# Edge rows in 4 KB pieces, fewer transfers, and source indices for seven pairs at a time in a graph layer

## The diff under test

Each partition now holds 32 consecutive edges of a pair (4 KB) where it held 16 of each block (twice 2 KB). Loads of edges, first rows and mask take three lanes in one transfer and the fourth in another; the store takes all four. The indices of seven pairs are loaded together into one of two halves, the first fourteen pairs' in the set-up. GpSimd waits for indices once in seven pairs, and SyncE loads the next at the fifth pair of seven, once the gathers of the seventh have landed. The scans keep their blocks; the transposes work on a half h of the 32 edges, across both blocks.

```diff
-        src_ix = sb("src_ix", [P, AHEAD, 2, GATHERS], U32)
+        src_ix = sb("src_ix", [P, 2, AHEAD, 2, GATHERS], U32)
-        def row_view(t, a, start):
-            return bass.AP(t.tensor, start * F, [[R * F, LANES], [2 * BLK * F, PAIRS], [BLK * F, 2], [1, R * F]])
+        def row_view(t, a0, a1):
+            return bass.AP(t.tensor, STARTS[a0] * F, [[STEP * F, a1 - a0], [2 * R * F, LANES], [2 * BLK * F, PAIRS], [1, 2 * R * F]])
+        lanes_of = [(0, A - 1), (A - 1, A)]
+        def of_half(t, h):
+            return by_rows(t.rearrange("p g e -> p (g e)"), 2 * R)[:, h * R:(h + 1) * R, :]
...
             def load_edges(j, slot):
-                for a in range(A):
-                    sp.dma_start(ea_rows[chunk(a), slot:slot + 1], ea_view[a][:, bass.ds(j, 1)]).then_inc(ea_loaded[slot], D)
+                for v, lanes in enumerate(lanes_of):
+                    sp.dma_start(ea_rows[chunks(*lanes), slot:slot + 1], ea_view[v][:, :, bass.ds(j, 1)]).then_inc(ea_loaded[slot], D)
...
-                for a in range(A):
-                    sp.dma_start(max_view[a][:, bass.ds(j, 1)], max_rows[chunk(a), slot:slot + 1]).then_inc(max_stored[slot], D)
+                sp.dma_start(max_view[:, :, bass.ds(j, 1)], max_rows[:, slot:slot + 1]).then_inc(max_stored[slot], D)
...
-                if indices:
+                if indices and k % AHEAD == IX_AT:
+                    half = k // AHEAD
                     for g in range(2):
-                        sp.wait_ge(src_gathered[k % AHEAD][g], turn * (2 * D * GATHERS) + (k // AHEAD + 1) * (D * GATHERS))
+                        sp.wait_ge(src_gathered[AHEAD - 1][g], turn * (2 * D * GATHERS) + (half + 1) * (D * GATHERS))
                         sp.sem_inc(loads_begun, 1)
-                    load_indices(j + AHEAD, k % AHEAD)
+                    load_indices(j + (2 * AHEAD - IX_AT), half, ix_loaded[half])
...
-            def gather_pair(slot, turn, chunks_before=None):
-                pool.wait_ge(ix_loaded[slot], (A * D) * turn + (0 if slot < EARLY else A * D))
-                pool.sem_inc(gathers_begun, 1)
+            def gather_pair(half, slot, chunks_before):
+                for b in range(BURSTS):
+                    pool.wait_ge(onehot_used, chunks_before + b)
+                    pool.sem_inc(gathers_begun, 1)
+                    gather_burst(half, slot, b)
+
+            def gather_turn(turn, half, loads):
+                pool.wait_ge(ix_loaded[half], loads * (A * D))
+                pool.sem_inc(gathers_begun, 1)
+                for slot in range(AHEAD):
+                    pool.wait_ge(src_turned, turn * (2 * AHEAD) + (slot * 2 + 2 - 2 * AHEAD))
+                    pool.sem_inc(gathers_begun, 1)
+                    gather_pair(half, slot, turn * (AHEAD * CHUNKS) + (slot + 2 - AHEAD) * CHUNKS)
...
-                for g in range(2):
-                    V.transpose(by_rows(ea_t[:, slot, g, :], R), ea_in[:, slot, g, :, :]).then_inc(ea_turned, 1)
+                for h in range(2):
+                    V.transpose(of_half(ea_t[:, slot, :, :], h), ea_in[:, slot, h, :, :]).then_inc(ea_turned, 1)
...
                 for g in range(2):
-                    wait(dve, max_turned, j * 2 + (g - 1))
                     wait(dve, max_scanned, j * 2 + g)
                     V.tensor_tensor_scan(max_t[:, g, :], ...).then_inc(max_scanned, 1)
-                    dve.wait_ge(max_scanned, j * 2 + (g + 1))
-                    V.transpose(max_out[:, slot, g, :, :], by_rows(max_t[:, g, :], R)).then_inc(max_turned, 1)
+                dve.wait_ge(max_scanned, j * 2 + 2)
+                for h in range(2):
+                    V.transpose(max_out[:, slot, h, :, :], of_half(max_t[:, :, :], h)).then_inc(max_turned, 1)
```

More of the change, by code:

```diff
@@ L25 @@
 EARLY = 6
+IX_AT = 4
+TURNS = PAIRS // AHEAD
 LEN = 2 * PAIRS * BLK
@@ L30 @@
 assert all(0 < s < LEN for s in STEPS)
+STEP = STEPS[0]
+assert STARTS[:-1] == [a * STEP for a in range(A - 1)]
+LOADS = 2
 PICKS = 4
@@ L221, in build @@
         ps_rows = [[bank(f"ps_rows{g}{h}") for h in range(SIDES)] for g in range(2)]
-        ps_first = ps_hid[2:4]
+        ps_first = ps_layers[:, 2:4, :]
         ps_v = ps_hid[0:2]
@@ L253, in build @@
         ea_loaded, first_loaded = by_slot("ea_loaded"), by_slot("first_loaded")
-        ix_loaded = [sem(f"ix_loaded{s}") for s in range(AHEAD)]
+        ix_loaded = by_slot("ix_loaded")
         mask_loaded, picks_loaded, max_stored = by_slot("mask_loaded"), by_slot("picks_loaded"), by_slot("max_stored")
@@ L271, in chunk, with chunks @@
             return slice(a * LANES, (a + 1) * LANES)
-        def row_view(t, a, start):
-            return bass.AP(t.tensor, start * F, [[R * F, LANES], [2 * BLK * F, PAIRS], [BLK * F, 2], [1, R * F]])
[L277 to L281, removed]
+        def row_view(t, a0, a1):
+            return bass.AP(t.tensor, STARTS[a0] * F, [[STEP * F, a1 - a0], [2 * R * F, LANES], [2 * BLK * F, PAIRS], [1, 2 * R * F]])
+        def chunks(a0, a1):
+            return slice(a0 * LANES, a1 * LANES)
+        lanes_of = [(0, A - 1), (A - 1, A)]
+        ea_view = [row_view(edge_attr, a0, a1) for a0, a1 in lanes_of]
+        first_view = [row_view(first_rows, a0, a1) for a0, a1 in lanes_of]
+        max_view = bass.AP(run_max.tensor, 0, [[LEN * F, A], [2 * R * F, LANES], [2 * BLK * F, PAIRS], [1, 2 * R * F]])
+        ix_view = [bass.AP(src.tensor, STARTS[a], [[GATHERS, LANES], [BLK, 2 * PAIRS], [1, GATHERS]]).bitcast(U32) for a in range(A)]
+        mask_view = [bass.AP(mask_dram.tensor, STARTS[a0], [[STEP, a1 - a0], [0, LANES], [2 * BLK, PAIRS], [1, 2 * BLK]]) for a0, a1 in lanes_of]
         picks_view = bass.AP(picks_dram.tensor, 0, [[0, P], [4 * WIDE, PAIRS], [1, 4 * WIDE]])
-        ea_rows = rows_in[:, 0]
-        first_rows_in = rows_in[:, 1]
-        max_rows = rows_in[:, 2]
+        ea_rows, first_rows_in, max_rows = (rows_in[:, n].rearrange("p s h c -> p s (h c)") for n in range(3))
         mask_rows_in = mask_in[:, :, :, :].rearrange("p s g e -> p s (g e)")
@@ L313, in all_stored @@
             for s in range(2):
-                eng.wait_ge(max_stored[s], A * D * (PAIRS // 2))
+                eng.wait_ge(max_stored[s], D * (PAIRS // 2))
         block_ = ctx.enter_context(nc.Block())
@@ L325, in clear, with load_indices @@
                     sp.dma_start(cleared[z], zeros[:, :]).then_inc(rows_cleared[z % CLEARS_IN_FLIGHT], D)
-            def load_indices(j, slot):
+            def load_indices(j, half, loaded):
                 for a in range(A):
-                    sp.dma_start(src_ix[chunk(a), slot:slot + 1], ix_view[a][:, bass.ds(j, 1)]).then_inc(ix_loaded[slot], D)
+                    sp.dma_start(src_ix[chunk(a), half, :, :, :].rearrange("l s g r -> l (s g) r"),
+                                 ix_view[a][:, bass.ds(j * 2, 2 * AHEAD)]).then_inc(loaded, D)
             def load_edges(j, slot):
-                for a in range(A):
-                    sp.dma_start(ea_rows[chunk(a), slot:slot + 1], ea_view[a][:, bass.ds(j, 1)]).then_inc(ea_loaded[slot], D)
+                for v, lanes in enumerate(lanes_of):
+                    sp.dma_start(ea_rows[chunks(*lanes), slot:slot + 1], ea_view[v][:, :, bass.ds(j, 1)]).then_inc(ea_loaded[slot], D)
             def load_first(j, slot):
-                for a in range(A):
-                    sp.dma_start(first_rows_in[chunk(a), slot:slot + 1], first_view[a][:, bass.ds(j, 1)]).then_inc(first_loaded[slot], D)
+                for v, lanes in enumerate(lanes_of):
+                    sp.dma_start(first_rows_in[chunks(*lanes), slot:slot + 1], first_view[v][:, :, bass.ds(j, 1)]).then_inc(first_loaded[slot], D)
             def load_mask(j, slot):
-                for a in range(A):
-                    sp.dma_start(mask_rows_in[chunk(a), slot:slot + 1], mask_view[a][:, bass.ds(j, 1)]).then_inc(mask_loaded[slot], D)
+                for v, lanes in enumerate(lanes_of):
+                    sp.dma_start(mask_rows_in[chunks(*lanes), slot:slot + 1], mask_view[v][:, :, bass.ds(j, 1)]).then_inc(mask_loaded[slot], D)
             def load_picks(j, slot):
                 sp.dma_start(picks_in[:, slot:slot + 1], picks_view[:, bass.ds(j, 1)]).then_inc(picks_loaded[slot], D)
-            for a in range(A):
-                sp.dma_start(src_ix[chunk(a), 0:EARLY], ix_view[a][:, 0:EARLY]).then_inc(early_ix_loaded, D)
+            load_indices(0, 0, early_ix_loaded)
             sp.dma_start(x_sb[0:PIECE], x_rows[0:PIECE]).then_inc(x_loaded, D)
@@ L380, in _ @@
             clear(60, ZDMAS)
-            for j in range(EARLY, AHEAD):
-                load_indices(j, j)
+            load_indices(AHEAD, 1, ix_loaded[1])
             all_cleared(sp)
@@ L431, in feed @@
                 store(j, slot)
-            TURNS = PAIRS // (2 * AHEAD)
-            with sp.Fori(0, TURNS - 1) as i:
+            DOUBLE_TURNS = PAIRS // (2 * AHEAD)
+            with sp.Fori(0, DOUBLE_TURNS - 1) as i:
                 for k in range(2 * AHEAD):
@@ L437, in _ @@
```

(69 more changed lines are left out.)

## The computation

```python
h = jnp.maximum(_layernorm(x, axis=-1), 0.0)               # x: 12500 nodes x 32
e_feat = jnp.concatenate([h[src], h[dst], edge_attr], -1)  # 400000 edges, sorted by dst
v = jax.nn.relu(e_feat @ W1 + b1) @ W2 + b2                # 96 -> 64 -> 32
x_cand = jax.ops.segment_max(v, dst, num_segments=12500)
out = x + jnp.maximum(x_cand, h)
```

## Where the time went without the edit

| what | value |
|---|---|
| profiled execution | 3296.16 us, span 3294.0 us, granted TensorE clock 0.973 |
| busy PE / ACT / DVE / POOL | 3008.5 / 2118.7 / 1880.0 / 2475.5 us |
| hardware queue q1 (plain transfers) | 176664 packets, 293.33 MB, 29.4% of 16 engines |
| software queue q0 (gathers and scatters) | 81568 packets, 41.91 MB, 8.6% |
| one pair on TensorE, early (starts of layer one at 369.15 and 397.05) | 27.90 us |
| one pair on TensorE, late (starts at 2871.72 and 2902.15) | 30.43 us |
| gathers of pairs 7 to 97 on POOL (377.70 to 3145.28) | 30.41 us a pair |
| last store: four issues from 3158.32, in | 1.73 us |

### Its profile

One profiled execution on the slowest core, in us unless ns is written; L12 is line 12 of the kernel. 1 busy time (PEld: TensorE's weight loads), 2 busy tenths in 40 slices (PEclk: granted clock), 3 DMA queues, 4 the chain that ended last, 5 costly groups with the idle time before them and its releaser, 6 DMA issues. The chain is left out here.

```text
span 3294.0 us, 59131 instructions
## 1 busy us (share of the span) xinstructions
PE 3008.5 (91%) x19600; PEld 2212.0 (67%) x19600; DVE 1880.0 (57%) x2400; ACT 2118.7 (64%) x2460; POOL 2475.5 (75%) x2558
## 2 busy tenths in 40 slices
PE   4999999999999999999999999999999999999800
PEld 3776777777777777777777777777666676666500
DVE  5311566666666666666666666666565556556523
ACT  1334777777777777777777777777666766766500
POOL 7777677777777777777777777777777777777756
PEclk9999999999999999999999999999999999999955
DMA  9921233334333333333333333333333333333221
GB/s 322 364 96 27 79 100 100 100 100 100 99 97 96 100 100 100 99 96 96 97 97 96 96 98 99 100 100 100 94 87 90 93 98 79 100 93 86 65 49 26
DMA packets 260829, 338.67 MB, mean 103 GB/s; under 512 B 102652, under 2 KB 146686, under 8 KB 260189
## 3 DMA queue, kind: packets, MB, share of 16 engines
q1 hardware_dynamic: 176664, 293.33, 29.4%
q0 software_dynamic: 81568, 41.91, 8.6%
q10 hardware_dynamic: 2464, 2.14, 0.2%
HBM read 228.49 MB, written 108.59 MB: 102 GB/s over the span
## 5 line engine op out<-in xcount | busy, mean ns | idle before, releaser
L468 POOL DMA_INDIRECT src_in<-h_dram,src_ix x2328 | 2248.0, 966 | 722.4 <-issue 708.9
L655 PE MATMUL ps_rows<-onehot,table 128*128 128x512 f32 x9800 | 2285.1, 392 | 52.7 <-DVE onehot L883 45.8
L655 PEld LDWEIGHTS ps_rows<-onehot,table 128*128 128x128 f32 x9800 | 1827.2, 188 | 533.1 <-DVE onehot L883 146.9
L587 ACT ACTIVATE onehot<-distance 128x1024 fp32r<-128x1024 bf16 x882 | 878.5, 1049 | 701.6 <-PE ps_rows L655 701.6
L582 ACT ACTIVATE distance<-picks,below_column 128x1024 bf16<-128x1024 int16 x882 | 955.9, 1139 | 0.0
L883 DVE TENSOR_SCALAR onehot<-picks,column 128x1024 fp32r<-128x1024 int16 x392 | 301.9, 791 | 241.4 <-PE ps_rows L655 241.4
L898 DVE SCALAR_TENSOR_TENSOR picked_rows<-picks,fold,ps_rows 128x512 f32<-128x512 int16 x196 | 135.8, 734 | 480.6 <-PE ps_rows L655 478.0
L910 DVE STREAM_TRANSPOSE src_t<-src_in 128x384 f32<-128x384 f32 x196 | 160.2, 868 | 299.5 <-DMA src_in<-h_dram,src_ix 299.5
L573 ACT ACTIVATE hid<-ps_layers,b_col 128x512 f32<-128x512 f32 x392 | 237.6, 689 | 114.9 <-PE ps_layers L681 114.9
L635 PE MATMUL ps_layers<-ea_t,rows_in 125*128 125x320 bf16 x980 | 269.1, 302 | 43.0 <-DVE rows_in L779 43.0
L936 DVE TENSOR_TENSOR_SCAN max_t<-mask_in,max_t,ps_layers 128x512 f32<-128x512 bf16 x196 | 247.6, 1263 | 49.3 <-PE ps_layers L690 49.3
(11 more groups left out here) (107 smaller groups left out, 991.7 us busy)
## 6 DMA issues: line engine op xcount, KB each, us to landing
picks<-picks_dram SPq DMA_DIRECT2D x98, 512.0 KB
rows_in<-in_edge_attr_dram SPq DMA_DIRECT2D x392, 128.0 KB
rows_in<-first_rows SPq DMA_DIRECT2D x392, 128.0 KB, 3.2
run_max<-rows_in SPq DMA_DIRECT2D x392, 128.0 KB
first_rows<-hid SPq DMA_DIRECT2D x100, 500.0 KB
src_in<-h_dram,src_ix POOLq DMA_INDIRECT x2328
mask_in<-mask_dram SPq DMA_DIRECT2D x392, 64.0 KB
src_ix<-in_src_dram SPq DMA_DIRECT2D x368, 3.0 KB
```

The costliest lines, as they stand in the source:

```text
L468: pool.indirect_dma_start(out=src_in[:, slot, g, r, :], out_offset=None, in_=rows[:, :], in_offset=bass.IndirectOffsetOnAxis(ap=src_ix[:, ...
L587: nc.scalar.activation(onehot[:, RING_AT[c] + BY_DVE[c] + k, :, :].rearrange("p g w -> p (g w)"), distance[:, k, :], ACT.Relu, bias=1.0, s ...
L655: mm = nc.tensor.matmul(ps_rows[g][side][:, 0:WIDE], table[:, i * SIDES + side, part, :], onehot[:, RING_AT[c] + t, g, :], start=(i + part ...
```

## Timing with the edit

About level: a run takes 0.13% more time than it did.

| kernel | median | runs | ratio to before |
|---|---|---|---|
| before | 3298.13 us | 32, 3295.61 to 3301.19 | |
| after | 3302.59 us | 32, 3300.45 to 3305.91 | 1.0013 (95%: 1.0008 to 1.0019) |

The change costs 4.5 us, 0.13%. The profiled execution of after has a span of 3301.6 us for 3294.0, with a granted TensorE clock of 0.964 for 0.973. (The two spans differ by more than the medians: before's profiled execution, 3296.16 us, lies 2.0 us under its median, after's, 3303.53 us, 0.9 us above.) The packets of q1 fell from 176664 to 114866 with the same bytes; the transfers became fewer and larger as meant, and the time did not follow.

A forecast was written before the change was run, and what follows sets the result against it. GpSimd's queue of gathers was taken to bound the kernel; 4.8 us kept at the loop's start, some 6.5 us for waits and increments and about 1 us at the last store summed to 12 us, giving 3288 us, range 3280 to 3297.

The forecast's parts named there:

- the third term of the sum: At the last store: one issue in place of four (1.73 us) saves about 1 us.
- the second term: In GpSimd's queue: one wait and one semaphore increment fewer a pair, 0.07 to 0.08 us, some 6.5 us over 91 pairs.
- The gathers on GpSimd bound the loop: Whole loop: GpSimd's queue of gathers takes 30.4 us a pair, TensorE alone 27.9, so the gathers decide.
- The start of the loop: At pair 7 the indices are already loaded; 8.3 us at the first gather shrink to 4.8 us kept.
- The SyncE wait once in seven pairs: Late in the loop: holds the mask load, puts TensorE some 20 us behind, regained at 2.5 us a pair; last gather decides.
- The transposes with the doubled step: VectorE's transposes step 32 elements for 16; with 1.41 us free before chunk 2's one-hot, up to a third more is hidden.
- the strongest way to slower: Transposes' time doubles, TensorE's pair grows 3 us to 31, end about 3500 us; slower by over 0.2% had chance 0.13.

## Afterwards

### Why the prediction was wrong

It said 12 us faster; the kernel became 4.5 us slower.

**The main cause: the last store landed late, because it ran on four DMA engines.** Before, each pair's maxima (512 KB) went out in four transfers of 32 partitions each; after, in one transfer whose view has the four lanes as its outermost dimension. The final 98 gathers wait for the last store. They began 4.35 us after its issue before and 11.20 us after it in the changed kernel. With the four store transfers put back into the changed kernel, and nothing else, it took 3295.70 us for 3302.59, and the gathers began after 4.39 us. With one transfer kept but the 128 partitions outermost (and final gathers that fetch other rows, in the same time) it took 3296.87 us, where the kernel before beside it took 3300.84; its packets report from 16 engines for 4, and the gathers began after 3.69 us. With the load of x, 1.37 MB, that follows the store moved out of its way nothing changed (3302.08 us), so it was not a matter of sharing the engines. The Trainium skill states the rule on the page "DMA: Bandwidth & Descriptors", in the section "Why a DMA increments its semaphore by 16 and not by 1": a transfer issued in hardware goes to the largest number of engines, at most 16, that divides the size of the slowest dimension of both its sides, and only these report. This case's traces agree: 4 reports a store with four lanes outermost, 16 with 128 partitions, 64 for four transfers of 32 partitions.

**The step that failed first** was therefore the third term of the sum, "the last store, one issue for four, about 1 us" in favour. It priced the store by its issue on SyncE, which did shrink from 1.73 to 0.54 us, and never asked when it lands. The landing was worth 7 us the other way, and only because nothing else is left to do while this one of the 98 stores lands; on the others VectorE waits two pairs later, and no page shows a wait for them. The loads with three lanes outermost run on three engines in the same way: with the indices changed alone q1, the queue of plain transfers, has 171608 packets, with the rows changed too and the store in four transfers 120746; of the 50862 fewer, 37632 are pieces (384 a pair) and 13230 are reports, 135 a pair, which is 3 loads times 64 less 3 and 16. That costs the time nothing that the runs resolve (3295.70 against 3294.66 us). The trace of the changed kernel has two such loads holding SyncE for 7.40 us.

**The step that failed second** was the second term: 6.5 us for the wait and the increment that leave GpSimd's queue in each pair. It was read off gathers of 1.02 and 1.20 us among gathers of 0.94, which were taken to be those behind a burst's wait and behind a pair's three. (Even so, 1.20 less 0.94 gives 0.087 us for each of three, not 0.07 to 0.08.) They are not behind a wait. Counted in program order the one of 1.20 us, at 2854.83, is the 11th of its pair's 24 and the one of 1.02 us, at 2862.57, the 17th; the waits stand ahead of the 1st, 7th, 13th and 19th. Both meet a compare of VectorE, the first that of 2855.15, the second this one:

```profile
2861.85 0.93 DVE L883 TENSOR_SCALAR onehot<-picks,column 128x1024 fp32r<-128x1024 int16 x1 [0.96 <-PE ps_rows L655]
```

With each burst's wait and increment done three times for once the kernel before took 3299.99 us for 3298.89, and the gathers their 966 ns: a wait that is already met costs GpSimd's queue nothing that these runs resolve. With the pair's wait for indices taken out in six pairs of seven, and nothing else of the change, the gaps between the gathers add up to what they were (663.8 us from the second burst of the loop on). From 500 to 2000 us of the kernel before, 915 of 1183 gathers met no compare of VectorE and took their 0.94 us; the other 268, beside a compare, were longer by 22 us in sum. With two more compares a pair the kernel took 3354.30 us for 3300.84. The long rows were thus VectorE's compares in GpSimd's way. The change adds none, but it shifts them against the gathers: in the traces of all five kernels with the new index loads the gathers from the second burst of the loop to the last are longer by 2.7 to 4.2 us in sum, and only those beside a compare are; with the waits tripled it was 0.9. That the shift is the cause is read from these traces, no run tested it. The Trainium skill, "SBUF — State Buffer", section "SBUF: two separate sides", says that the two engines share a pair of ports under an exclusive lock, and that some VectorE instructions lock GpSimd out while they run. The traces agree that the one delays the other, but the delay (0.07 to 0.28 us a gather on average) is shorter than the compare (0.75 us); that the port is the cause no run here shows.

**What held.** The gathers on GpSimd bound the loop in every kernel, as the prediction had it: they follow each other with the same gap from the second burst of the loop to the last. The start of the loop: indices that are there save GpSimd's wait for them (12.92 us), of which the look-ups take back more than half. The prediction kept 4.8 us (by its rows the first gather could move by 8.5 us, not 8.3); the whole change's trace has the second burst 4.1 us earlier against TensorE, since 0.8 us pass between the end of a chunk's look-up (382.07) and the gather behind it (382.85), which the forecast left out. With the indices changed alone the kernel was 4.2 us faster (3294.66 against 3298.89). The SyncE wait once in seven pairs: TensorE's pair grew to 42.0 us there and the next to 32.4, some 19 us in all where about 20 were forecast, and VectorE waits for gathered rows again from pair 92 of 98 on (from pair 66 before), so TensorE had caught up before the end. TensorE's lower granted clock (0.964 for 0.973) is no part of the loss either: the kernel with the indices changed alone shows 0.965 to 0.967 and is faster than before. The transposes with the doubled step: 6% and 4% longer for those two, inside VectorE's free time; that they might double was the strongest way to slower, and was off by far.

**The sum, corrected:** 4.1 us gained at the start, nothing for the waits, some 3 lost again in longer gathers, about 7 lost at the store: 6 us slower by the traces. The traces of before and after differ by 7.6 us, and the other 1.6 are that TensorE came to the loop that much later in after's execution, which varies by 2 us among the profiles. By the medians it is 4.5, between 2.6 and 6.3 by the interval. The medians also put the store at 7 us; they leave some 3 us of gain for the rest of the change, where the traces leave 1. Each trace is one execution, so how much of the start's gain an average run keeps stays open.

### What to carry to other kernels

Before several transfers are joined into one, look at the outermost dimension of both views: here a transfer with 3 or 4 outermost in memory ran on 3 or 4 of 16 engines, and one with the 128 partitions outermost on all. Fewer issues and fewer packets were worth nothing off the critical path, and the one transfer that somebody waits for is priced by its landing, not by its issue. Before an oddly long row is put down to a wait ahead of it, count its place and see what the other engines do at that moment: in the kernel before, the gathers at the four waits' own places took 0.970 us on average and the others 0.961.

### What the runs showed of the hardware

- One store of 512 KB: 8.5 to 8.9 us of packets on four engines at about 60 GB/s, 1.7 us on sixteen; four transfers of 128 KB 2.4 us.
- A queue's packet count, pieces apart, tells the number of engines: each engine that has a share of a transfer reports once with 4 bytes.
- 728 met waits with as many increments on GpSimd: 1.1 us by the medians, with an interval of 0.9993 to 1.0011 that holds zero.
- VectorE's compares of int16 into fp32r lengthen GpSimd's indirect transfers beside them: 0.94 us becomes 1.02 to 1.3 in the rows shown, and 1.40 at the most. 196 more of them cost 53.5 us, 0.27 us each, although VectorE is busy for only 59% of that kernel's span.
